# Row sums of an attention unit: three parts brought together by accumulating transfers, and one round of sum matmuls in place of three

## The diff under test

Row sums of all units but the last are brought together in `part[:, slot, 0]` by GpSimd: one accumulating transfer adds the last tile (64 partitions of 1792 floats, 448 KB), a second adds the other half (128 partitions, 896 KB), once the first has landed. PE then runs one round of sum matmuls, beside the ninth tile of the next unit instead of the third; ACT's copy of the sums moves there too. The ring place of the last tile is given back to ACT by the first transfer instead of by the sum matmuls. The last unit keeps the three rounds.

```diff
--- before.py
+++ after.py
@@ -615,6 +615,7 @@
     UNITS = U * B
     RING = 8
     LAG = 2
+    SUMS_AT = 8

     ADDS = NK - 3
     SINGLE = 6
@@ -649,6 +650,7 @@
         padded = sem("padded")
         scored, exps, pv_done, added = sem("scored"), sem("exps"), sem("pv_done"), sem("added")
         summed, sum_copied, out_copied = sem("summed"), sem("sum_copied"), sem("out_copied")
+        merged = ctx.enter_context(nc.semaphore("b_merged"))
         res_stored = [sem(f"res_stored{s}") for s in range(2)]
         max_read, max_all, shifted, gate = sem("max_read"), sem("max_all"), sem("shifted"), sem("gate")

@@ -767,6 +769,15 @@
                                         start=False, stop=True)
             last.then_inc(summed, 1)

+        def merged_sums(pe, u, slot, side):
+
+            pe.wait_ge(merged, 32 * (u + 1))
+            sum_ps = scores[:, 3 * side, 0:CW]
+            for h in range(HG):
+                last = nc.tensor.matmul(sum_ps[h * HD:(h + 1) * HD], k["ones"][:], part[:, slot, 0, h, :],
+                                        start=True, stop=True)
+            last.then_inc(summed, 1)
+
         def add_probs(dve, u, slot, kt, ring):

             if kt in (0, 2, NK - 1):
@@ -832,18 +843,16 @@
                     for n in range(NK * UNITS + LAG):
                         u, kt = divmod(n, NK)
                         if u < UNITS:
-                            if u and kt == LAG + 1:
+                            if u and kt == SUMS_AT + 1:
                                 pe.wait_ge(sum_copied, START + u)
                             score(n)
-                        if u and kt == LAG:
-                            side = (n + 1) % 2
-                            if u < UNITS:
-                                pe.wait_ge(exps, START + 2 * (NK + n))
-                            row_sums(pe, u - 1, (u - 1) % 2, side, (NK * u - 1) % RING)
+                        if u < UNITS and u and kt == SUMS_AT:
+                            pe.wait_ge(exps, START + 2 * (NK + n))
+                            merged_sums(pe, u - 1, (u - 1) % 2, (n + 1) % 2)
                         if n >= LAG:
                             values(n - LAG)
                     u = UNITS
-                    row_sums(pe, u - 1, (u - 1) % 2, (NK * u + LAG + 1) % 2, (NK * u - 1) % RING)
+                    row_sums(pe, u - 1, (u - 1) % 2, 0, (NK * u - 1) % RING)

                 def exact():
                     def unit(b, g, u, slot, use):
@@ -892,18 +901,18 @@
                             v, j = divmod(n - RING, NK)
                             act.wait_ge(pv_done, START + NK + n - RING + 1)
                             if j == NK - 1:
-                                act.wait_ge(summed, START + 1 + v + 1)
+                                act.wait_ge(merged, 32 * v + 16)
                             else:
                                 act.wait_ge(added, START + ADDS * (v + 1) + added_with(j))
                         exp(n, slice(SINGLE, SINGLE + 1), slice(0, 1))
                         exp(n, slice(3 * (n % 2), 3 * (n % 2) + 3), slice(1, HG))
                         if u and kt == LAG - 1:
                             copy_out(act, nc.scalar.copy, u - 1, (u - 1) % 2, (u - 1) // 2)
-                        if u and kt == LAG:
+                        if u and kt == SUMS_AT:
                             copy_sums(act, nc.scalar.copy, u - 1, (u - 1) % 2, (n + 1) % 2)
                     u = UNITS
                     copy_out(act, nc.scalar.copy, u - 1, (u - 1) % 2, (u - 1) // 2)
-                    copy_sums(act, nc.scalar.copy, u - 1, (u - 1) % 2, (NK * u + LAG + 1) % 2)
+                    copy_sums(act, nc.scalar.copy, u - 1, (u - 1) % 2, 0)

                 def exact():
                     def unit(b, g, u, slot, use):
@@ -971,6 +980,17 @@

             @block.gpsimd
             def _(pool):
+                def fast():
+                    for u in range(UNITS - 1):
+                        total, other = part[:, u % 2, 0], part[:, u % 2, 1]
+                        pool.wait_ge(exps, START + 2 * NK * (u + 2))
+                        pool.wait_ge(added, START + ADDS * (u + 1) + added_with(NK - 3))
+                        pool.dma_start(total[0:KLAST], prob[0:KLAST, (NK * (u + 1) - 1) % RING], accum_op=ALU.add) \
+                            .then_inc(merged, 16)
+                        pool.wait_ge(added, START + ADDS * (u + 2))
+                        pool.wait_ge(merged, 32 * u + 16)
+                        pool.dma_start(total, other, accum_op=ALU.add).then_inc(merged, 16)
+
                 def exact():
                     with pool.Fori(0, B * U) as i:
                         u = Turn(pool, i)
@@ -985,7 +1005,9 @@
                     for s in range(2):
                         nc.gpsimd.memset(k_st[g][s][:, T:].bitcast(F32), 0.0).then_inc(padded, 1)
                 ok = pool.value_load(k["bounded"][0:1, 0:1])
-                with pool.If(ok < 1):
+                with pool.If(ok > 0):
+                    fast()
+                with pool.Else():
                     exact()


```

## The program it belongs to

```python
# layer 0; x is (4, 56, 56, 256), so 3136 tokens an image, 8 heads of 32
q, k, v = qkv[0], qkv[1], qkv[2]          # of the group-normalized x
attn = jnp.einsum('bnqd,bnkd->bnqk', q * scale, k * scale)
attn = jax.nn.softmax(attn, axis=-1)      # exp(score) / its sum over the keys
out = jnp.einsum('bnqk,bnkd->bnqd', attn, v)
...
x = x + _L0_conv_ref(_gn(x), L0_conv_w_qkv, L0_conv_w_proj)
# layer 1: row-wise attention with a sigmoid, on the group norm of that
x = x + _L1_conv_ref(_gn(x), ...)
```

## The kernel as it stood

| what | value |
|---|---|
| median of 3 runs | 3399.72 us (3397.36 to 3400.26) |
| the profiled execution's own time | 3397.31 us |
| its span in the profile | 3395.6 us |
| PE busy | 3150.7 us (93%) |
| PE weight loads busy | 1486.1 us (44%) |
| DVE busy | 2874.0 us (85%) |
| ACT busy | 2742.9 us (81%) |
| POOL busy | 177.5 us (5%) |

### Its profile

One profiled execution on the slowest core, in us unless ns is written; L12 is line 12 of the kernel. 1 busy time (PEld: TensorE's weight loads), 2 busy tenths in 40 slices (PEclk: granted clock), 3 DMA queues, 4 the chain that ended last, 5 costly groups with the idle time before them and its releaser, 6 DMA issues. The chain is left out here.

```text
span 3395.6 us, 78999 instructions
## 1 busy us (share of the span) xinstructions
PE 3150.7 (93%) x32842; PEld 1486.1 (44%) x32842; DVE 2874.0 (85%) x2058; ACT 2742.9 (81%) x3449; POOL 177.5 (5%) x146
## 2 busy tenths in 40 slices
PE   6998999999999999999999999999999999958988
PEld 5886333333333333333333333333333333327777
DVE  6875988898889988898889988898889888867775
ACT  4555988899888988898899988998889988844443
POOL 2111000000000000000000000000000000013331
PEclk9999999999999999999999999999999999979999
DMA  7778200010011002000200020002000000036552
GB/s 257 285 285 299 83 18 18 28 57 18 18 42 46 15 18 72 21 10 18 75 18 12 15 75 18 18 10 75 18 18 12 15 18 18 12 93 159 152 150 77
DMA packets 129204, 226.42 MB, mean 67 GB/s; under 512 B 10416, under 2 KB 115312, under 8 KB 127856
## 3 DMA queue, kind: packets, MB, share of 16 engines
q1 hardware_dynamic: 128880, 221.74, 20.2%
HBM read 117.87 MB, written 103.83 MB: 65 GB/s over the span
## 5 line engine op out<-in xcount | busy, mean ns | idle before, releaser
L884 ACT ACTIVATE b_prob<-b_scores 128x448 f32<-128x448 f32 (+1 forms) x2800 | 2385.0, 918 | 71.8 <-PE b_scores L738 71.8
L785 DVE TENSOR_TENSOR b_part<-b_part,b_prob 128x1792 f32<-128x1792 f32 x1120 | 2177.5, 2019 | 6.3 <-ACT b_prob L884 0.4
L748 PE MATMUL b_out<-b_prob,b_v_st 128*32 128x448 f32 x11200 | 1344.2, 551 | 0.2 <-ACT b_prob L884 0.2
L738 PE MATMUL b_scores<-b_q_st,b_k_st 32*128 32x448 f32 x16800 | 1235.9, 395 | 11.1 <-DMA b_k_st<-k_scratch 9.8
L738 PEld LDWEIGHTS b_scores<-b_q_st,b_k_st 32*128 32x128 f32 x16800 | 693.6, 183 | 1053.1 <-ACT b_prob L884 926.8
L781 DVE TENSOR_TENSOR b_part<-b_prob 128x1792 f32<-128x1792 f32 x112 | 226.5, 2022 | 286.7 <-ACT b_prob L884 286.7
L748 PEld LDWEIGHTS b_out<-b_prob,b_v_st 128*32 128x32 f32 x11200 | 231.1, 108 | 443.5 <-issue 442.2
L763 PE MATMUL b_scores<-b_part,ones 128*32 128x448 f32 x896 | 136.1, 738 | 116.3 <-issue 110.2
L1309 POOL TENSOR_TENSOR c_att<-c_att,c_inv 128x448 f32<-128x448 f32 x56 | 73.7, 1337 | 2751.2 <-DMA c_inv<-inv_scratch 2751.1
L796 ACT COPY b_res<-b_scores 128x448 f32<-128x448 f32 x56 | 29.8, 532 | 191.0 <-PE b_scores L766 191.0
L763 PEld LDWEIGHTS b_scores<-b_part,ones 128*32 128x32 f32 x896 | 33.8, 127 | 172.9 <-issue 165.6
(11 more groups left out here) (124 smaller groups left out, 2053.7 us busy)
## 6 DMA issues: line engine op xcount, KB each, us to landing
q_scratch<-a_parts SPq DMA_DIRECT2D x56, 448.0 KB, 7.3
k_scratch<-a_parts SPq DMA_DIRECT2D x56, 448.0 KB, 7.2
b_q_st<-q_scratch SPq DMA_DIRECT2D x56, 448.0 KB, 3.5
a_x_in<-in_x SPq DMA_DIRECT2D x28, 448.0 KB, 8.0
xT_scratch<-a_xT SPq DMA_DIRECT2D x4, 3136.0 KB, 10.4
att_scratch<-b_res SPq DMA_DIRECT2D x56, 224.0 KB
c_yT<-xT_scratch SPq DMA_DIRECT2D x28, 448.0 KB, 5.4
c_att<-att_scratch SPq DMA_DIRECT2D x28, 448.0 KB, 4.5
```

Of the source, the lines that this page charges most:

```text
L738: last = nc.tensor.matmul(scores[:, bank_of(side, h), 0:CW], k_st[g][ks][rows, cols], q_st[rows, slot, qs, :], start=n == 0, stop=n == len ...
L748: last = nc.tensor.matmul(out_ps[h * HD:(h + 1) * HD, 0:CW], v_st[g][:, kt, h * HD:(h + 1) * HD], prob[:, ring, h, :], start=kt == 0, stop ...
L785: nc.vector.tensor_tensor(out, out, prob[:, ring(kt)], ALU.add).then_inc(added, 1)
L884: nc.scalar.activation(prob[0:m, n % RING, to, :], scores[0:m, of, 0:CW], ACT.Exp, bias=-SHIFT) \
```

## Expected

ACT's exponentials were taken to bound each unit: 42.5 + 0.5 + 1.0 + 0.4, or 44.5 us, plus 0.8 us of waiting, 45.3 against about 47.8 before; 55 x 2.5, about 140 us less, gives 3260 us, range 3208 to 3400.

## Measured

Change in run time: +0.98%.

The changed kernel takes 3430.15 us, the median of 4 runs (3423.48 to 3444.04), beside 3398.54 us for the kernel before: a ratio of 1.0098, with a 95% interval of 1.0066 to 1.013. It is slower by about 32 us; the forecast was 3260 us.

What follows compares the result with a forecast made beforehand.

Steps and rivals of the forecast that it cites:

- That ACT sets the pace and that a unit takes 44.5 us once the sums wait for nothing: Whole unit: 42.5 us of exponentials on ACT plus 0.5, 1.0 and 0.4 us; about 180 us less over 55 units.
- That the way before was long because of DVE and three rounds: At the old sums: PE waits 2.04 us for DVE, three rounds take 0.75 us each, ACT idles 2.42 us before the copy.
- The window of the transfers: Time for both transfers: from about 1.6 us into the next unit, after DVE's last additions, to about 14 us.
- The price of the transfers: Both accumulating transfers in series: 10.5 us at plain rate, 21 us at double; assumed near the low end, 0.8 us waiting a unit.
- What a wait costs: PE's wait at the ninth tile: 0.8 us a unit added to 44.5, giving 45.3 us, with no clock effect counted.
- The strongest way to slower: Accumulation costs double, PE waits about 7 us at the ninth tile: unit 51.5 us, kernel about 3600 us; slower overall 0.17.

## Afterwards

### Why the prediction was wrong

The main cause of the slower kernel: GpSimd's two accumulating transfers, the second behind the first, land 14 to 17 us after the last exponential of a unit, and PE comes to the sums 12.2 us after it. PE then waits 2 to 4.8 us a unit with the scores of the following tiles behind it in its order, and in 49 of 55 units its clock falls to half around that wait. So ACT stood idle for 302.6 us at the sums and before exponentials, and for 262.8 us in the kernel before. With the transfers left out the kernel took 3220 us, and with the sums merely moved four tiles further 3220.5 us, against 3430 us.

**That ACT sets the pace and that a unit takes 44.5 us once the sums wait for nothing**: right. I counted 25 tiles at 1.70 us, two copies and about 1.0 us of idle time behind one of them; measured with the sums four tiles later: 44.7 us a unit. The forecast gain of 55 x 3.3, about 180 us, is there in that kernel: 3399.1 - 3220.5 = 178.5 us. DVE does not set the time, as said.

**That the way before was long because of DVE and three rounds**: right. With the three rounds kept and only put beside the sixth tile, behind DVE's last addition, the kernel took 3280.8 us. So of the 178.5 us, 118 are the place, and 60 come with one round in time in place of three (its sums also stand further back, at the thirteenth tile; with one round at the ninth and no transfers it was the same 3220 us).

**The window of the transfers**: right in length. I gave them 12.4 us, from about 1.6 to about 14 us into the unit; the timeline has 12.2 us, from the last exponential to the end of the ninth tile's scores.

**The price of the transfers**: this step failed, and with it the forecast. A plain load of 448 KB lands in 3.5 us, so I bounded the pair by 10.5 us (plain) and 21 us (double), and put it near the low end, with 0.8 us of waiting a unit, because a part of 3.5 us is fixed. With the window of 12.4 us that puts the pair at 13.2 us. Measured: 7.1 us for the 448 KB, all of double; 0.5 us to the second issue (1.5 in one unit); 6.4 us, in parts of the run up to 8.6 us, for the 896 KB, which is near the plain rate of 7.0 us and far from the double of 14. Together that is 13.9 to 16.9 us, so about 2 to 5 us too late. I read "part of it is fixed" as a reason for the low end, though no row showed an accumulating transfer, and I went by one load: in the profile of the changed kernel plain transfers of 448 KB land in 3.3 to 9.0 us. The Trainium skill's page "DMA: Bandwidth & Descriptors" (Anatomy of one DMA — SWDGE (gpsimd) path) fits a transfer of GpSimd's queue, without a word on accumulation there, as 2.0 us plus the bytes at 436 GB/s. By that the pair would take about 3.1 + 4.1 us, an estimate from that page of the Trainium skill; the trace disagrees for accumulating transfers, with 7.1 and 6.4 to 8.6. The Trainium skill's page "Collectives: The Full Stack" (The bandwidth ceiling) says of a reduce-scatter that its addition needs two source reads and so runs at about half the rate of a plain gather. The 7.1 us beside 3.6 us of the plain load agree for the first transfer, though the two also differ in their queue and in their ends; the second, twice the bytes in 6.4 us, does not agree.

**What a wait costs**: missing from my sum. I put down a wait as its own length. Where PE stood still for 4.2 us the granted clock went to 0.52 for the next 5.9 us, the sum matmuls took 1.72 us and not 0.96, and ACT idled 2.38 us behind the copy and not 1.0. Over the run ACT's idle time before the copies is 149 us more than with the sums four tiles later (155.6 and 7.0), and before exponentials 60 us more (147.0 and 87.0); together they make most of the 221 us between the two spans (3442.3 and 3221.8). By unit: 44.7 us, 2.7 us more idle before the copy and 1.1 us more before exponentials make 48.5; measured, from the first sum copy (394.4 us) to the 55th (3016.4 us), 48.6 us a unit on the mean, where the forecast had 45.3. The kernel before had a smaller share of this, in 30 of 55 units (46.9 and 48.6 us, mostly in turn).

**The strongest way to slower** that I named, PE waiting at the ninth tile because accumulating costs double, came in part: PE waited there, 2 to 4.8 us where I had 7, but only the first transfer took double its plain time. By my own bounds that wait would have been 21 - 12.4, or 8.6 us, and not 7. I gave slower a chance of 0.17 with two bounds of 10.5 and 21 us around a window of 12.4, most of that interval on the wrong side. The bounds should have spoken louder than the hope for the low end.

What stays open: why the first transfer takes 7.1 us. That accumulating makes it is not shown, since no plain transfer was run in its place. The late landings of the second, 2 us later in parts of the run, go with packets of the instruction queues; the last section has the numbers, but no run changed those packets.

### What to carry to other kernels

Work moved off an engine into a chain of transfers is free only while the chain lands before its reader comes: write the chain's landings beside the reader's place, and if the bounds lie on both sides of it, put the reader further back. Here a constant of 12 in place of 8 turned 32 us lost into 178 us gained. An engine that works in order passes a wait on to everything behind it, and a wait of PE can be paid a second time in its clock.

### What the runs showed of the hardware

An accumulating transfer of 448 KB on 64 partitions took as long as one of 896 KB on 128, with 7.1 and 6.4 us in the pair below. In the queue's lines for 1191 to 1200 us (the first) and 1199 to 1207 us (the second) of the changed kernel, packets, MB, and the packets' time as a share of 16 engines:

```profile
q0 software_dynamic: 80, 0.46, 54.6%
```

```profile
q0 software_dynamic: 144, 0.92, 57.3%
```

16 engines were busy for 0.546 x 9, about 4.9 us, on 0.46 MB, and for 0.573 x 8, about 4.6 us, on 0.92 MB. Per byte the first costs twice the second. The store of 224 KB that is issued meanwhile does not make that: from 1192 to 1197.25 us only q0 moved packets, all 0.46 MB of the first transfer, and the store's packets (q1) ran from 1197.25 to 1199 us:

```profile
q0 software_dynamic: 64, 0.46, 93.2%
```

```profile
q1 hardware_dynamic: 144, 0.23, 36.8%
```

Whether the 64 partitions make it was not tried.

The second transfer lands late where an instruction queue of the profile (q8, q14) moves a packet. In the 23 units of the changed kernel in which none started within 6.7 us of the issue, it landed in 6.38 to 6.41 us; in the other 32 it took 6.63 to 8.57 us. With the sums four tiles later it was 6.38 to 6.41 us in 19 units without such a packet and 6.42 to 8.65 us in 36 with one. The unit of the timeline above, whose second transfer took 8.6 us, from 2418 to 2428 us:

```profile
q0 software_dynamic: 144, 0.92, 46.4%
q8 instruction: 1, 0.02, 0.6%
q14 instruction: 1, 0.01, 0.2%
```

Its own packets took 0.464 x 10, again about 4.6 us, so the 2 us more are not work of its own. This is a match in time; no run tried it.

DVE's additions did not suffer from the transfers: 2018 ns a piece with them and 2019 before.
